# Edge loads, degree one-hots, two tiles of h, the last evictions, 34 record columns and the records' load change their places in a four-layer graph kernel

## The diff under test

Eight edits, in the order of the program's time:

- SP's fills of `T0` wait until all edge loads have landed.
- `one_hot(0..3)` moves from steps 11, 13, 15, 17 to steps 14 to 17; `degrees(0..3)` from 12, 14, 16, 18 to 15 to 18.
- `lt[0]` and `lt[1]` lie in another region; `load_h(0)` and `load_h(1)` wait only for what used that region earlier and for the rows themselves, and are issued before the bias row of the second SAGE layer.
- SOON is 112: 112 record columns are scattered before the edge stage, 55 columns remain, 40 of them beside the heads and 15 behind.
- The three exponentials of tile 0 stand behind the last five evictions.
- `put_logits(161)` stands before the gathers of column 166.
- `vv` is loaded once into `v[:,1]`; ACT rounds from there into `v[:,0]`.
- The load of the records stands after `load_u(9)`; `late_scales` after the last tile of rebuild 1; PE's small product `sc` after build 1.

A table BESIDE_BUILD names the rebuilds that have late products; its values give the places that they had before.

```diff
-SOON = 78
+SOON = 112
...
-        lt = [at(f"lt{i}", [128, D], F32, O + 163.5 + 4 * i) for i in range(NL)]
+        lt = [at(f"lt{i}", [128, D], F32, O + kb) for i, kb in enumerate((103.5, 107.5, 163.5, 167.5))]
...
-                if n in (12, 14, 16, 18):
-                    degrees((n - 12) // 2)
+                if 15 <= n < 19:
+                    degrees(n - 15)
...
-                if n in (11, 13, 15, 17):
-                    one_hot((n - 11) // 2)
+                if 14 <= n < 18:
+                    one_hot(n - 14)
...
-                    if r == 1 and i == 0:
+                    if r == 1 and i == 9:
                         late_scales()
...
                     act.activation(t10[:, 0:1], onesf[:, 0:1], ACT.Exp).then_inc(*A.tick())
-                    w.wait_ge(*V("ee", LAST_B))
-                    for h in range(3):
-                        exponentials(0, h)
                 for m in range(TALL[g] // 2, TALL[g]):
                     put_u(g, m)
...
             A.at["s8",] = A.n
+            w.wait_ge(*V("ee", LAST_B))
+            for h in range(3):
+                exponentials(0, h)
...
-                copy(vv[r % 2][:, 0, :, :], vv[r % 2][:, 0, :, :].bitcast(F32), "v", r)
+                copy(vv[r % 2][:, 0, :, :], vv[r % 2][:, 1, :, :].bitcast(F32), "v", r)
...
             w.wait_ge(*G("zero_w"))
+            w.wait_ge(*edges("edges"))
+            w.wait_ge(*edges_to("edges"))
             fill(T0[0], zero_c, 0, TPAD).then_inc(*t0_fill0.tick("t0"))
...
-                if i < NL:
+                if i < 2:
+                    w.wait_ge(*V("rec"))
+                    w.wait_ge(*P("place"))
+                    w.wait_ge(*gi_out("gi"))
+                elif i < NL:
                     w.wait_ge(*P("so", 0, 3, 9))
...
             load_weights(1, 0, 0)
+            for i in range(2):
+                load_h(i)
             w.wait_ge(*psum.out["so", 0, 3, 9] if Signal.counted else V.now())
             bias_rows(bb1).then_inc(*b_in.tick("bb1"))
...
-                for t in range(2):
-                    sp.dma_start(vv[r % 2][:, t, :, :].bitcast(F32), VD[r].rearrange("m p d -> p m d")).then_inc(*v_in[r % 2].tick(r))
+                sp.dma_start(vv[r % 2][:, 1, :, :].bitcast(F32), VD[r].rearrange("m p d -> p m d")).then_inc(*v_in[r % 2].tick(r))
...
             load_up(1)
-            for a in pt_put:
-                w.wait_ge(*a("last"))
-            w.wait_ge(*gi_out("gi"))
-            sp.dma_start(recs_i[:, :, :], PT.rearrange("(p a) f -> p a f", p=128)).then_inc(*recs_in.tick())
...
+                    if r == 0 and i == 4:
+                        load_records()
```

More of the change, by code:

```diff
@@ L69 @@
 FAR = 1 << 20
-SOON = 78
+SOON = 112
 NGB, NUB, NYB, NOH, NZX, NLW = 6, 5, 3, 4, 3, 4
 LATE_SET = (0, 0, 0, 0, 1, 0)
+BESIDE_BUILD = {3: 0, 4: 1, 5: 2, 6: 3}
 AHEAD = 3
@@ L805, in tensor @@
             build(0)
+            build(1)
             ps = psum.take("sc")
@@ L810, in tensor @@
                       stop=True).then_inc(*P.tick("sc"))
-            build(1)
             for i in range(5):
                 turn_x3(i)
-            build(2)
-            for i in range(5, NT):
-                turn_x3(i)
-            for r in range(3, NBR):
+            for r in range(2, NBR):
                 build(r)
-                if r < 6:
+                if r == 2:
+                    for i in range(5, NT):
+                        turn_x3(i)
+                if r < 6 and r in BESIDE_BUILD:
                     for i in range(NT):
-                        late_unit(r - 3, i)
+                        late_unit(BESIDE_BUILD[r], i)
             for u, i in BEFORE:
@@ L1760, in vector @@
                         low_up(r + 1)
-                    if r == 1 and i == 0:
+                    if r == 1 and i == 9:
                         late_scales()
-                    if r >= 3 and 0 < i < 9:
-                        low_late(8 * (r - 3) + i - 1)
+                    if r in BESIDE_BUILD and 0 < i < 9:
+                        low_late(8 * BESIDE_BUILD[r] + i - 1)
                 if r in (1, 2):
@@ L2262, in scalar @@
                         high_up(r + 1)
-                    if r >= 3 and i < 8:
-                        high_late(8 * (r - 3) + i)
+                    if r in BESIDE_BUILD and i < 8:
+                        high_late(8 * BESIDE_BUILD[r] + i)
                     if r == 4:
@@ L2271, in scalar @@
                     for i in range(NT):
-                        put_late_y(r - 3, i)
+                        put_late_y(BESIDE_BUILD[r], i)
             for s in y_out:
@@ L2446, in gpsimd @@
                 if t >= LAG:
-                    put_logits(t - LAG)
-            for t in range(ET - LAG, ET):
+                    put_logits(t - LAG + (t == ET - 1))
+                if t == ET - 2:
+                    put_logits(t - LAG + 1)
+            for t in range(ET - LAG + 1, ET):
                 put_logits(t)
@@ L2667, in sync @@
             load_weights(1, 0, 0)
+            for i in range(2):
+                load_h(i)
             w.wait_ge(*psum.out["so", 0, 3, 9] if Signal.counted else V.now())
             bias_rows(bb1).then_inc(*b_in.tick("bb1"))
-            for i in range(NL):
-                load_h(i)
-            for i in range(NL, NT):
+            for i in range(2, NT):
                 load_h(i)
@@ L2783, in sync, with load_records @@
             load_up(1)
-            for a in pt_put:
-                w.wait_ge(*a("last"))
-            w.wait_ge(*gi_out("gi"))
-            sp.dma_start(recs_i[:, :, :], PT.rearrange("(p a) f -> p a f", p=128)).then_inc(*recs_in.tick())
-            sp.dma_start(turns[:, :], GI).then_inc(*recs_in.tick("recs"))
+            def load_records():
+                for a in pt_put:
+                    w.wait_ge(*a("last"))
+                w.wait_ge(*gi_out("gi"))
+                sp.dma_start(recs_i[:, :, :], PT.rearrange("(p a) f -> p a f", p=128)).then_inc(*recs_in.tick())
+                sp.dma_start(turns[:, :], GI).then_inc(*recs_in.tick("recs"))
             w.wait_ge(*P("z3", 9, 1))
@@ L2795, in sync @@
                         load_up(r + 2)
+                    if r == 0 and i == 4:
+                        load_records()
                     if r == 1 and i < 4:
                         load_late(i)
-                    if r >= 3:
-                        q = 8 * (r - 3)
-                        if i == 0 and r > 3:
+                    if r in BESIDE_BUILD:
+                        q = 8 * BESIDE_BUILD[r]
+                        if i == 0 and q > 0:
                             load_late(q + 3)
```

## The computation

```python
x = _layernorm(x + _L0_gnn_ref(x, edge_index, W, b))            # GCN: out[r] = sum over edges norm * (x @ W.T + b)[col]
x = _layernorm(x + _L1_gnn_ref(x, src, dst, ...))               # two SAGE layers: h @ W_self + mean(h[src]) @ W_neigh + b
x = _layernorm(x + _L2_gnn_ref(x, edge_index, ...))             # GAT: rms norm, W_down, 4 heads x 64, softmax by dst, W_up
x = _layernorm(x + _L3_gnn_ref(x, edge_index, edge_type, ...))  # RGCN, 8 relations, then a gate
# in the last layer
for r in range(8):
    mask = (edge_type == r)
    out += (segment_sum(msgs * mask, dst) / max(cnt_r, 1)) @ weight[r]
z = concatenate([out, x]) @ w_gate + b_gate
h = tanh(out) * z + x * (1 - z)
```

## Where the time went without the edit

| | us |
|---|---|
| median of 3 runs | 3166.48 |
| the three runs | 3163.24, 3166.48, 3175.91 |
| the profiled execution, its own time | 3167.61 |
| its span, first to last instruction | 3165.8 |
| PE busy | 2889.5 (91%) |
| POOL busy | 1862.6 (59%) |
| DVE busy | 1762.6 (56%) |
| ACT busy | 1040.7 (33%) |

### Profiler output for the unedited kernel

How to read it: one execution, slowest core, us unless ns; L and a number is a source line. 1 busy time by engine, 2 the same in 40 slices (tenths; PEclk the granted TensorE clock), 3 DMA queues, 4 the chain that set the end, 5 groups by cost and what they waited for, 6 DMA issues and landing times.

```text
span 3165.8 us, 42426 instructions
## 1 busy us (share of the span) xinstructions
PE 2889.5 (91%) x16497; PEld 1893.2 (60%) x16497; DVE 1762.6 (56%) x2947; ACT 1040.7 (33%) x1310; POOL 1862.6 (59%) x1677
## 2 busy tenths in 40 slices
PE   3999998999999999999999999399689999989787
PEld 3566667899889985444444444296565554333366
DVE  5897575652253345344434443496362237988987
ACT  0232224211121132212222221384353325666744
POOL 3888854555555542777777777375567205767643
PEclk8999999999999999999999999699889999999999
DMA  8686555443343344554555553454696648888832
GB/s 250 160 204 129 91 202 172 133 137 108 106 164 115 113 153 127 159 165 148 177 158 177 159 156 113 166 189 166 253 388 244 232 157 288 283 282 286 281 107 95
DMA packets 273995, 569.19 MB, mean 180 GB/s; under 512 B 87118, under 2 KB 110691, under 8 KB 272416
## 3 DMA queue, kind: packets, MB, share of 16 engines
q1 hardware_dynamic: 96936, 255.09, 23.5%
q0 software_dynamic: 93280, 139.03, 16.5%
q10 hardware_dynamic: 83578, 172.37, 15.1%
HBM read 415.10 MB, written 170.61 MB: 185 GB/s over the span
## 4 chain that ended last, share of the span: by engine, by line
PE 49%; DMA 16%; POOL 12%; DVE 11%; issue 9%; ACT 3%; SPq 0%; ACTq 0%; DVEq 0%; POOLq 0%
PE ps L430 30%; DMA EM<-ee,adr 6%; POOL EM L2432 4%; POOL gr L2442 4%; POOL gl L2442 3%; DMA yg<-YD,recs_i 3%; DVE yp L1777 3%; PE ps L538 3%; PE ps L798 2%; PE ps L796 2%; PE ps L797 2%; PE ps L435 2%; DMA PT<-rest_i 1%; PE ps L492 1%; PE ps L493 1%
## 5 line engine op out<-in xcount | busy, mean ns | idle before, releaser
L711 PE MATMUL ps<-sl,x 128*128 128x512 f16 (+1 forms) x1120 | 428.2, 382 | 22.0 <-ACT ue L2137 17.1
L430 PE MATMUL ps<-wb,xh 128*128 128x256 f16 (+1 forms) x2560 | 427.5, 274 | 8.4 <-DVE xl L1264 5.4
L712 PE MATMUL ps<-sl,x 128*128 128x512 f16 (+1 forms) x1120 | 427.9, 382 | 0.0
L713 PE MATMUL ps<-sl,x 128*128 128x512 f16 (+1 forms) x1120 | 427.8, 382 | 0.0
L2496 POOL DMA_INDIRECT yg<-YD,recs_i x204 | 263.0, 1289 | 269.1 <-DMA YD<-yo 146.0
L430 PE MATMUL ps<-wb,xl 128*128 128x256 f16 (+1 forms) x1280 | 350.1, 274 | 0.0
L2374 POOL DMA_INDIRECT T<-times,adr x167 | 284.0, 1701 | 73.0 <-issue 39.0
L1582 DVE TENSOR_TENSOR gl<-gl,gr 128x768 f32<-128x768 f32 (+1 forms) x56 | 53.5, 955 | 408.8 <-DMA gr<-XR,ei 408.8
L430 PEld LDWEIGHTS ps<-wb,xh 128*128 128x128 f16 (+1 forms) x2560 | 254.8, 101 | 38.0 <-DVE xl L1264 6.7
L1777 DVE SCALAR_TENSOR_TENSOR yp<-yg,recs_i,yp 128x1024 f16<-128x1024 f32 x204 | 252.0, 1282 | 33.1 <-ACT yp L2282 32.1
L2282 ACT ACTIVATE yp<-yg,recs_i 128x1024 f16<-128x1024 f32 x204 | 228.0, 1143 | 117.3 <-DMA yg<-YD,recs_i 108.1
(11 more groups left out here) (386 smaller groups left out, 6206.8 us busy)
## 6 DMA issues: line engine op xcount, KB each, us to landing
UD<-ue ACTq DMA_DIRECT2D x126, 256.0 KB, 3.1
uu<-UD SPq DMA_DIRECT2D x63, 512.0 KB, 6.9
YD<-yo ACTq DMA_DIRECT2D x63, 512.0 KB
rf<-in_L_gnn_weight ACTq DMA_DIRECT2D x112, 256.0 KB, 3.0
sw<-in_L_gnn_weight SPq DMA_DIRECT2D x112, 256.0 KB, 3.5
EM<-neg ACTq DMA_DIRECT2D x40, 625.0 KB
eb<-EM SPq DMA_DIRECT2D x9, 2500.0 KB, 9.3
vv<-VD SPq DMA_DIRECT2D x14, 1024.0 KB, 11.6
```

The lines of the kernel that those rows point to most:

```text
L430: i = pe.matmul(ap, l, r, start=(q == 0), stop=(q == len(pairs) - 1))
L711: pe.matmul(ps[0:r, :], high, t[:, 0, :], start=(k == 0), stop=False)
L712: pe.matmul(ps[0:r, :], high, t[:, 1, :], start=False, stop=False)
L713: i = pe.matmul(ps[0:r, :], low, t[:, 0, :], start=False, stop=(k == 7))
```

## Forecast, written ahead of the run

PE's queue of products was taken as the bound, except where it stalls. Terms -7.5 (first scatter), -14 (attention), -24 (rebuilds) sum to -45.5: 3167.6 to 3122.1 profiled, predicted median 3121 us, range 3098 to 3143.

## Timing with the edit

New time over old: 0.9875, so faster.

| | before | changed |
|---|---|---|
| median of 4 runs, us | 3164.86 | 3126.47 |
| lowest to highest | 3156.21 to 3175.91 | 3111.84 to 3138.43 |
| profiled execution, its own time | 3167.61 | 3138.43 |
| its span | 3165.8 | 3136.7 |

The ratio is 0.9875, with a 95% interval of 0.983 to 0.9919: the change is faster, by 38 us at the medians. The forecast was 3121. The profiled execution is the slowest of the four, so its stages add up to 29.2 us of gain and not to 38.

A forecast was written before the change was run, and what follows sets the result against it.

The forecast's parts named there:

- The three places: First logit scatter, attention and rebuilds were to carry the whole gain: -7.5, -14 and -24 us.
- Start, +6.5: Kernel start: edges load first and land near 16 us, so fills and everything behind them come 6.5 us later.
- the rival of late edges: Start: edges, bound by their own stream, land at 36.20 again and delay the fills; total 3137 us, chance 0.08.
- Degree blocks, -10.5: Projection steps: with no step making both table kinds, waits and clock loss shrink by 10.5 us, between 8 and 19.6.
- Rows of h, -7.5: Second SAGE layer: `lt[0]` and `lt[1]` load stages early, so PE's 7.5 us wait for rows of h goes.
- Records, the first scatter at 1255.0: Before the edge stage: 34 more records at 1.97 us each; POOL sets the first logit scatter, 7.5 us earlier.
- Edge stage, 0: From first to last logit scatter: POOL's chain stays the same, so its length changes by 0.
- Last evictions, -14: Attention: evictions first bring tile 1's logits earlier, cutting PE's 14.9 us wait and short waits; -14, between -10 and -16.
- Rebuilds, -24: First rebuilds: u rows freed earlier, then DMA-bound at 0.40 MB/us; -24 us, between -8 and -34.
- the 3.3 at which that rival begins: Edge-stage rival: POOL is late; from 3.3 us per record the change loses; about 3190 us, chance 0.03.
- all goes through: Rival: records at 1.9 us, -16 at attention and -39 at rebuilds give -65; total 3101 us, chance 0.08.
- The last case: Rival across the three terms: one holds, new waits absorb the others; total 3158 us, chance 0.05.

The follow-up runs named there:

- r2_records78: The change with 78 instead of 112 records ahead of the edge stage: median 3139.4 us, ratio 0.9916 to the kernel before.
- s3_recs_early78: The change with 78 records and the records' load, `late_scales` and `sc` back at their old places: 3134.8 us, ratio 0.9909 to the kernel before.
- r3_exps_back: The change with tile 0's three exponentials ahead of the last five evictions again: 3142.6 us, ratio 0.994 to the kernel before.
- r4_fills_free: The change without the wait of the T0 fills for the edge loads: 3122.1 us, ratio 0.9884 to the kernel before.
- s4_degrees_back: The change with degree one-hots and degree products back in their old steps: 3133.3 us, ratio 0.9893 to the kernel before.
- w1_after: The changed kernel run again without any edit: 3129.2 us, ratio 0.9879 to the kernel before on the same chip.
- s1_vv_twice: The change with VD loaded in two copies again: 3127.4 us, ratio 0.9914 to the kernel before.
- t1_bias_first: The change with the first layer's bias row loaded ahead of x and W: 3123.3 us, ratio 0.9853 to the kernel before.

## Review

### Why the prediction was right, and where its steps failed

The three places carry the gain as said, and r2_records78, s3_recs_early78 and r3_exps_back show it for the last two. The number is better than its parts. For the profiled execution the sum said 3122.1 us, and it took 3138.4: the first scatter came 2.0 us later than said, the edge stage took 7.6 more, attention 0.2, the rebuilds 4.1 and the sums by record 3.5. The median of the four executions lies 12 us below the profiled one, in stages that no profile shows; that 3121 is only 5 us from it is in part luck.

- **Start, +6.5.** Right in kind, a little too much: DVE's first bias sum came at 92.3 to 94.4 in the three profiles of the change, 3.7 to 5.7 us later than the 88.64 before. Against r4_fills_free, which differs by this edit alone, it is 7.4 to 9.5 us; the fills took 39.41 us in the one profile and 35.51 in the other, so the start itself varies by some microseconds. The edges land at 15.6, near the 16 worked out. Edges alone took 10.54 us in the chain, and the window in which they load shows how slow such a load is; the columns are those of the earlier trace rows:

```profile
5.00:16.00 11.00, 0.00 (x0) 0.00 (x0) 0.32 (x1) 0.00 (x0) 0.00 (x0) 1.00 0.06 19
```

  A DMA share of 0.06 is one engine of sixteen. By a rule of the Trainium skill ("DMA: Bandwidth & Descriptors", "Why a DMA increments its semaphore by 16 and not by 1") 127 partitions go through a single engine; the trace agrees, with this 0.06. So the pace is the single engine's, as in the rival of late edges, but it is a pace of 10 us, not 36; that rival is out. Nor is it the same whatever runs beside it, as the prediction took from the rule: beside the fills DVE could cast the edges only at 36.20 us before and at 32.2 in r4_fills_free, against 15.6 to 15.8 with the edges alone.
- **Degree blocks, -10.5.** Right: s4_degrees_back took 110.6 us for these steps against 100.1 in w1_after, 10.5 more.
- **Rows of h, -7.5.** This step failed. The `lt` wait went, and in its place, one operation later, PE waits for the split weights and rows of the same stage:

```profile
856.30 0.58 PE L431 MATMUL ps<-wb,xh 128*128 128x256 f16 x2 [5.29 <-DVE xl L1166]
```

  Then its clock is down for the first group of products, which takes 5.28 us where the next take 2.62:

```profile
849.00:856.00 7.00, 2.01 (x19) 1.77 (x17) 4.62 (x6) 4.91 (x7) 3.30 (x4) 0.90 0.62 198
856.00:862.00 6.00, 5.70 (x30) 4.21 (x31) 1.47 (x3) 0.38 (x1) 2.26 (x4) 0.55 0.56 223
862.00:880.00 18.00, 18.00 (x168) 16.60 (x166) 9.59 (x16) 8.73 (x16) 7.36 (x8) 1.00 0.67 210
```

  The clock is no new loss: behind the `lt` wait it was down as well (0.50, the lower of its two levels, from 861 to 865 us). Before, the third group of 24 products of that stage began at 872.33, now at 865.94, 6.4 us earlier. PE came to the stage 4.5 us early, so 1.9 us of gain are this edit's, not 7.5. The prediction asked what the wait had been for and not what was late next: in DVE's program the splits of the weights (`wb`, to 854.83) stand behind the last sums of the stage before, and the splits of the turned rows (`xl`) behind them, while PE had turned its tiles by 851.0. All thirteen profiles with this edit show the same 5.3 us.
- **Records, the first scatter at 1255.0.** The price was a little high: the 34 added records took 61.7 us (1170.32 to 1231.99), 1.81 each, against 1.97 assumed; the DMA share from 1171 to 1232 us was 0.36, not the 0.61 that the prediction took from the end of this stretch. But the bound was wrong: the prediction let POOL decide (1255.0) and had DVE ready at 1251.0. POOL was ready at 1248.0, 8.94 us ahead of the scatter; DVE was late by what the rows of h did not give, and decided at 1257.0. Two errors of opposite sign left 2 us.
- **Edge stage, 0.** Its length varies over 14 us between profiles, which the prediction took as fixed because there was one profile. In the profiled execution it cost 7.6 us, more than the first term was worth; over all profiles of the change it lies 1 to 8 us above the single one of before. Whether its mean differs is open.
- **Last evictions, -14.** Right in size and place: -13.8, -11.9 and -15.5 in three profiles, and undone by one edit. PE's wait for tile 1 is 5.85 us in the profiled execution and 0.6 in w1_after, where PE was slower; tile 1's turn begins 18.1 us after the first turned exponential in both.
- **Rebuilds, -24.** Right in kind, 4 us too much: -19.9, -19.3, -22.1. Build 2 began at 2289.0 and not at 2275. The DMA engines were not busy from 2205 on, as the prediction had it, but from 2215:

```profile
2201.00:2215.00 14.00, 8.49 (x25) 6.27 (x24) 7.56 (x17) 1.36 (x2) 0.00 (x0) 0.76 0.00 0
2215.00:2225.00 10.00, 10.00 (x45) 8.11 (x44) 3.58 (x6) 7.92 (x7) 0.00 (x0) 1.00 0.94 341
2225.00:2289.00 64.00, 50.20 (x218) 39.30 (x218) 28.45 (x45) 33.14 (x33) 30.28 (x52) 0.89 1.02 395
```

  The mis-sized term is the traffic that is left once the first u buffers come free. The prediction let 1.2 of 28.0 MB move before that, 8 us after the first product of the rebuilds, and 26.8 MB after it, in 67 us. In the trace nothing moves in those 8 us, and the last two windows hold 3.4 + 25.3 = 28.7 MB in 74 us: 1.9 MB more, or 4.7 us at 0.40 MB/us. The saved copies of `vv` were counted too high as well: with two copies the same stretch of s1_vv_twice holds 29.7 MB, 1.0 more and not 2, and build 2 begins 83.3 us after the first product instead of 80.7 to 81.9. Of the three parts of the edit, the 34 records freed the rebuilds; one copy of `vv` gave about 2 us of PE's time, and the place of the load nothing that shows.
- **Nothing slower.** The records at 1.81 us were far from the 3.3 at which that rival begins. That all goes through did not come either; its line that no window shows more than 0.40 MB/us was misread (the earlier trace rows has 408 GB/s), but nothing in the sum hangs on it. The last case, that one term holds and the others are absorbed, is half true for the earliest stages: of the 11.9 us that the second SAGE layer began earlier, 5.5 reach the first scatter.

### What to carry to other kernels

When an edit removes a wait, look up what the engine would need next and when that is made; here the next operand was 5.3 us behind the one that was waited for. Work that is moved into an engine's idle time has a price only at the point where that engine is awaited next: 112 records just fit behind DVE as it is, and with 96 an earlier DVE brought the first scatter forward, in both profiles. And before giving a stage a fixed length, look at two profiles of it.

### What the runs showed of the hardware

- In the four profiles in which PE reached the second SAGE layer at 838 to 841 us, POOL's 167 gathers of multiplicities, which run beside that layer, ended at 1024 to 1029 us; in the ten other profiles they ended at 1014 to 1022. The list itself took 305 to 312 us against 298 to 306. In the program each of these gathers waits for the landing of the one before the last; two views of the same tile, of t1_bias_first and of the change:

```profile
  DMA cg<-BD,adr: 125.5, 119
```

```profile
  DMA cg<-BD,adr: 120.1, 117
```

  119 waits took 125.5 us against 117 waits of 120.1, half of the 10.7 us by which the list ended later; the other half was there when it began (719.8 against 714.3). That an earlier PE brings the loads of its layer into the list and so lengthens it would fit; it is not shown, and which transfers delay the gathers was not tried.
- At the start of attention PE's granted clock stayed at 0.50, the lower of its two levels, in w1_after, with PE busy for 18.58 of 19.30 us; in the change's profiled execution the mean there was 0.77. The row of w1_after:

```profile
2010.70:2030.00 19.30, 18.58 (x86) 17.75 (x87) 17.80 (x18) 11.50 (x8) 10.16 (x6) 0.50 0.76 309
```

- Three loads of logits queued one behind the other do not slow the first: 8.87 us against 9.00.
- The length of the edge stage, 167 columns of two gathers and one scatter, spreads from 732.5 to 746.1 us over the fourteen profiles, of eleven kernels, 2%.
